# Two gate banks taken in turn by the steps of a GRU, and the next step's biases and inputs placed directly behind the state's products

## The chip, the cores and the metric

The kernel runs on one core of a Trainium2 chip. The metric is the device time of one execution in microseconds (us); lower is better. The kernel before takes 2220.88 us (median of 3 runs, 2220.83 to 2221.25). "PE" is TensorE (matrix products), "ACT" is ScalarE, "DVE" is VectorE, "POOL" is GpSimd and "SP" is SyncE, which issues most DMA transfers. A "bank" is one of the eight PSUM banks that PE writes and ACT and DVE read.

## The reference

Four layers update `x` of shape (64, 32, 256). The change is in the first two, each a GRU over the 32 time steps followed by a feed-forward network:

```python
def cell(h, x):
    gi = x @ W_ih + b_ih
    gh = h @ W_hh + b_hh
    i_r, i_z, i_n = jnp.split(gi, 3, axis=-1)
    h_r, h_z, h_n = jnp.split(gh, 3, axis=-1)
    r = jax.nn.sigmoid(i_r + h_r)
    z = jax.nn.sigmoid(i_z + h_z)
    n = jnp.tanh(i_n + r * h_n)
    h_new = (1.0 - z) * n + z * h
    return (h_new, h_new)
...
x = x + _L0_ffn_ref(_L0_cond_ref(cond_2048, x, ...), L0_ffn_w_gate_up, L0_ffn_w_down)
x = x + _L1_ffn_ref(_L1_cond_ref(cond_2048, x, ...), L1_ffn_weight1, L1_ffn_weight2, L1_ffn_weight3)
x = x + _L2_ffn_ref(_L2_cond_ref(x, 1, ...), ...)
x = x + _L3_ffn_ref(_L3_cond_ref(x, cond_2048, ...), ...)
```

Layer 0's feed-forward quantizes its input and its hidden rows to 8-bit integers and multiplies with ternary weights (gate and up, `silu(a) * b`, then down). Layer 1's is `silu(x @ w1.T) * (x @ w2.T) @ w3.T` with weights that have gone through a 4-bit format. Layers 2 and 3 (mixture of experts, attention) follow and are not touched.

## The kernel before

The whole kernel is written out instruction by instruction for each engine; an engine works through its own list in that order, and semaphores tie the lists together. Nothing is scheduled by a program: where a line stands in `pe_round`, `act_round`, `dve_round` or in the loops of `phase_layer1` is where it runs.

**One GRU step** (batch 64, width 256; `gru_parts`). The four gate parts of a step stand in one bank, `A`, which is bank 0: the input part of n (columns 0 to 127), r and z (128 to 383), the state part of n (384 to 511); the 256 features lie as two halves of 64 partitions. The pieces of a step are:

- `pe_fill` (L374, L377): two bias products with `start=True`, then four products of the step's input with `W_ih`, which don't need the state. It waits (L372) until DVE has read the bank for the last time in the step before (`n_summed`, L414).
- `pe_step` (L394): four products of the state with `W_hh`, after `h_ready`.
- ACT: sigmoid of r and z (L403), `1 - z` (L405), tanh (L407).
- DVE: `h_n * r` (L412), plus `i_n` (L414), `z * h` (L415), `n * (1-z)` (L418), the new rows (L421).
- `pe_turn` (L383): PE transposes the new rows into bank 1 (`TURN`); ACT copies them out (L399), which makes `h_ready` for the next `pe_step`.

So the chain from step to step is L394, L403, L412, L414, L407, L418, L421, L383, L399, and again L394. This document counts from the start of a step's first L394 and calls L383 "the turn".

**Layer 0** (`phase_layer0`): 16 rounds `g` of two steps, with the feed-forward of earlier rounds laced in. The even step of a round has, on PE, the transpose of the round before's states (L497) and the first half of gate and up (L485: two products into bank 3, two into bank 4) between L394 and `pe_fill`, and behind the turn the transposes L508 and L514. The odd step has L521 and the second half of gate and up before `pe_fill`, and the down products (L533) behind the turn. On ACT the odd step's list after the tanh is: copy L564 (needs L521), the gate's sigmoid L541 (needs the two products of bank 3), the rounding step L571 (1.24 us), and only then L399. The even step's list is L541, then the copies L554 and L558 (of L508 and L514), then L399. On DVE L541 is followed by L580, L585, then by the hidden row's maximum L617 and four small operations, by L594, and then by the next even step's L412. Layer 0's rounds 0 and 1 have no gate and up yet.

**Layer 1** (`phase_layer1`): 32 steps; from step 5 on each step carries three items of a feed-forward list on PE: "up" (eight products, L923) and "down" (four products, L934), in turn. The first item of a step stands between L394 and `pe_fill`, the other two behind the turn. Even steps from step 8 on have a down first, then up and down; odd ones an up first, then down and up. Steps 0 to 4 and 6 have no first item.

Of the kernel before, what the change touches and what calls it, by code (L numbers as in the profile page):

```python
# [10 lines left out]
ALU = mybir.AluOpType  # L11
ACT = mybir.ActivationFunctionType
# [52 lines left out]
def wait(eng, sem, value):  # L65

    if not isinstance(value, int) or value > 0:
        eng.wait_ge(sem, value)  # L68
# [276 lines left out]
def gru_parts(nc, m, layer, c, xT):  # L345


    done = T * layer
    s = Names()
    (s.mm, s.rz_sig, s.z_rest, s.n_tanh, s.n_gated, s.n_summed, s.z_times, s.n_times, s.h_rows, s.h_turned, s.h_ready) = (  # L350
        m.sem("gru_" + k) for k in (
            "mm", "rz_sig", "z_rest", "n_tanh", "n_gated", "n_summed", "z_times", "n_times", "h_rows",
            "h_turned", "h_ready"))
    s.h = [c(KD, 2 * B) for _ in range(2)]
    rows, zc, n, t, zh, e = (c(P) for _ in range(6))
    rz = c(2 * P)
    r, z = rz[:, 0:P], rz[:, P:2 * P]
    A, TURN = m.bank[0:2]
    IN_AT, RZ_AT, HN_AT = slice(0, P), slice(P, 3 * P), slice(3 * P, 4 * P)
    bias = m.gate_bias[layer]  # L360
    by_half = lambda v: v.rearrange("p k (g c n) -> p k c g n", g=3, c=KD)
    wih, whh = by_half(m.wih[layer]), by_half(m.whh[layer])
    half = lambda c0: slice(c0 * B, (c0 + 1) * B)

    def slot(q):

        q %= 4
        return s.h[q // 2][:, :, (q % 2) * B:(q % 2 + 1) * B]

    def pe_fill(eng, step):  # L370

        wait(eng, s.n_summed, done + step)  # L372
        for c0 in range(KD):
            nc.tensor.matmul(A[half(c0), :], m.ones16[0:3, 0:B], bias[:, c0, :, :], start=True, stop=False)  # L374
        for k in range(KD):
            for c0 in range(KD):
                nc.tensor.matmul(A[half(c0), 0:3 * P], xT[:, k, step * B:(step + 1) * B], wih[:, k, c0, :, :],  # L377
                                 start=False, stop=False)

    def pe_turn(eng, step):  # L380

        eng.wait_ge(s.h_rows, done + step + 1)
        nc.tensor.transpose(TURN[:, 0:P], rows, m.ident).then_inc(s.h_turned, 1)  # L383

    def pe_step(eng, step):

        if step:
            eng.wait_ge(s.h_ready, done + step)
            h = slot(step - 1)
        else:  # L390
            h = m.condT
        for k in range(KD):
            for c0 in range(KD):
                last = nc.tensor.matmul(A[half(c0), P:4 * P], h[:, k, :], whh[:, k, c0, :, :], start=False, stop=k == KD - 1)  # L394
        last.then_inc(s.mm, 1)

    def act_turned(eng, step):
        eng.wait_ge(s.h_turned, done + step + 1)
        nc.scalar.activation(slot(step), TURN[:, 0:P].rearrange("p (k b) -> p k b", k=KD), ACT.Copy).then_inc(s.h_ready, 1)  # L399

    def act(eng, step):
        eng.wait_ge(s.mm, done + step + 1)
        nc.scalar.activation(rz, A[:, RZ_AT], ACT.Sigmoid).then_inc(s.rz_sig, 1)  # L403
        eng.wait_ge(s.rz_sig, done + step + 1)
        nc.scalar.activation(zc, z, ACT.Identity, bias=m.ones[:, 0:1], scale=-1.0).then_inc(s.z_rest, 1)  # L405
        eng.wait_ge(s.n_summed, done + step + 1)
        nc.scalar.activation(n, t, ACT.Tanh).then_inc(s.n_tanh, 1)  # L407

    def dve(eng, step):
        before = rows if step else m.cond_tok  # L410
        eng.wait_ge(s.rz_sig, done + step + 1)
        nc.vector.tensor_tensor(t, A[:, HN_AT], r, ALU.mult).then_inc(s.n_gated, 1)  # L412
        eng.wait_ge(s.n_gated, done + step + 1)
        nc.vector.tensor_tensor(t, t, A[:, IN_AT], ALU.add).then_inc(s.n_summed, 1)  # L414
        nc.vector.tensor_tensor(zh, z, before, ALU.mult).then_inc(s.z_times, 1)  # L415
        eng.wait_ge(s.z_rest, done + step + 1)
        eng.wait_ge(s.n_tanh, done + step + 1)
        nc.vector.tensor_tensor(e, n, zc, ALU.mult).then_inc(s.n_times, 1)  # L418
        eng.wait_ge(s.n_times, done + step + 1)
        eng.wait_ge(s.z_times, done + step + 1)  # L420
        nc.vector.tensor_tensor(rows, zh, e, ALU.add).then_inc(s.h_rows, 1)  # L421

    s.done, s.slot = done, slot
    s.pe_fill, s.pe_turn, s.pe_step, s.act_turned, s.act, s.dve = pe_fill, pe_turn, pe_step, act_turned, act, dve
    return s

# [8 lines left out]
def works(tile):  # L435

    return not isinstance(tile, int) or 0 <= tile < NSUB


def phase_layer0(nc, m, w, x1T):  # L440
# [7 lines left out]
    gru = gru_parts(nc, m, 0, c, m.x0T)  # L448
# [17 lines left out]
    s = Names()  # L466
# [13 lines left out]
    def pe_gate_up(g, p, j):  # L480
        pe = nc.tensor
        wait(pe, s.hid_done, (g - 2) * 2 + j)
        for to, col, done in ((G, j, s.gate_done), (U, 2 + j, s.up_done)):
            for k in range(KD):
                last = nc.tensor.matmul(to[:, :], qT[p][:, k, :], m.wgT[:, k, col * TILE:(col + 1) * TILE],  # L485
                                        start=k == 0, stop=k == KD - 1)
            last.then_inc(done, 1)

    def pe_round(g, p):
        pe = nc.tensor  # L490
        if works(g):
            gru.pe_step(pe, g * 2)
        if works(g - 1):
            pe.wait_ge(gru.h_ready, g * 2)
            wait(pe, s.hqT_copied, g - 1)
            for k in range(KD):
                last = nc.tensor.transpose(HS[:, k * P:(k + 1) * P], gru.h[(p + 1) % 2][:, k, :], m.ident)  # L497
            last.then_inc(s.h_transposed, 1)
        if works(g - 2):
            pe.wait_ge(s.hqT_copied, g - 1)  # L500
            pe_gate_up(g, p, 0)
        if works(g):
            gru.pe_fill(pe, g * 2 + 1)
            gru.pe_turn(pe, g * 2)
        if works(g - 5):
            pe.wait_ge(s.x1_done, g - 4)
            for k in range(KD):
                last = nc.tensor.transpose(X1[:, k * P:(k + 1) * P], x1[(p + 1) % 2][:, k * P:(k + 1) * P], m.ident)  # L508
            last.then_inc(s.x1_transposed, 1)
        if works(g - 4):  # L510
            pe.wait_ge(s.hid_quant, g - 3)
            wait(pe, s.hidT_copied, g - 4)
            for a in range(F0 // P):
                last = nc.tensor.transpose(HID16[:, a * P:(a + 1) * P], hidq[:, a * P:(a + 1) * P], m.ident16)  # L514
            last.then_inc(s.hid_transposed, 1)
        if works(g):
            gru.pe_step(pe, g * 2 + 1)
        if works(g - 1):
            pe.wait_ge(s.h_quant, g)
            for k in range(KD):  # L520
                last = nc.tensor.transpose(HS16[:, k * P:(k + 1) * P], hq[:, k * P:(k + 1) * P], m.ident16)  # L521
            last.then_inc(s.hq_transposed, 1)
        if works(g - 2):
            pe_gate_up(g, p, 1)
        if works(g):
            if works(g + 1):
                gru.pe_fill(pe, g * 2 + 2)
            gru.pe_turn(pe, g * 2 + 1)
        if works(g - 4):
            pe.wait_ge(s.hidT_copied, g - 3)  # L530
            wait(pe, s.x1T_copied, g - 4)
            for a in range(F0 // P):
                last = nc.tensor.matmul(X1[:, 0:D], hidT[p][:, a, :], m.wdT[:, a, :], start=a == 0, stop=a == F0 // P - 1)  # L533
            last.then_inc(s.down_done, 1)
# [342 lines left out]
def phase_layer1(nc, m, x1T, x2T, load_next):  # L877
# [4 lines left out]
    gru = gru_parts(nc, m, 1, c, x1T)  # L882
# [9 lines left out]
    s = Names()  # L892
# [45 lines left out]
    def pe_items(pe, todo):  # L938
        for i in todo:
            if i % 2 == 0 and i // 2 < CHUNKS:  # L940
                pe_up(pe, i // 2)
            elif i % 2 == 1 and i // 2 >= LAG:
                pe_down(pe, i // 2 - LAG)

    with nc.Block() as block:
        @block.tensor
        def _(pe):
            pe.wait_ge(m.ld_gru1, 48)
            gru.pe_fill(pe, 0)
            for t in range(LAST + 1):  # L950
                todo = list(items(t))
                if t < T:
                    gru.pe_step(pe, t)
                    pe_items(pe, todo[:1])
                    if t + 1 < T:
                        gru.pe_fill(pe, t + 1)
                    gru.pe_turn(pe, t)
                    pe_items(pe, todo[1:])
                else:
                    pe_items(pe, todo)  # L960
# [1624 lines left out]
```

## Time and profile before

| | |
|---|---|
| median of the timed runs | 2220.88 us |
| the profiled execution | 2213.49 us |
| its span in the trace | 2211.8 us |
| mean granted PE clock | 0.904 of full speed |
| layer 0's 32 steps and the down of their last tiles start in | 67.9 to 266 us |
| layer 1's 32 steps | 387.2 to 578.6 us |
| PE busy over the span | 1772.4 us (80%) |
| DVE, ACT busy | 1261.4 us (57%), 742.0 us (34%) |

The page gives shares over the whole kernel, but the change touches two stretches of together 390 us. Those are to be read by themselves: for each piece of a step, when it starts after the step's first product, and what the engine that starts it was doing until then. A timeline row gives start, duration, engine, line, operation, names and count, and in brackets how long the engine was idle before and which instruction ended that wait.

### The profile page before, as it was taken

The page shows a single profiled execution, that of the slowest core. Times are in us where ns is not written, and L with a number is a line of the kernel's source. Part 1 is how long each engine was busy: PE and PEld are TensorE (multiplying, and loading weights), DVE is VectorE, ACT ScalarE, POOL GpSimd, SP SyncE. Part 2 cuts the span into 40 slices and gives each one's busy share as a digit, 9 for nine tenths or more (in the row PEclk, how much of TensorE's full clock was granted, in tenths as well). Part 3 has the DMA queues.
Part 4 walks back from the last instruction along what each step waited for, and adds up shares of the span by engine and source line. Part 5 has one row for each costly group of instructions (what it writes and reads, how often), then busy time and mean ns, then how long its engine had stood idle before and what let it go on. Part 6 is the DMA issues. An engine that isn't in the chain of part 4 may idle for free. (4 is left out here: it accounts for less than half of the span.)

```text
span 2211.8 us, 28990 instructions
## 1 busy us (share of the span) xinstructions
PE 1772.4 (80%) x9724; PEld 1249.5 (56%) x9740; DVE 1261.4 (57%) x2750; ACT 742.0 (34%) x1761; POOL 66.0 (3%) x81
## 2 busy tenths in 40 slices
PE   1788720899857999999599998999979944999992
PEld 1333310355516877778276666667634433999991
DVE  6577779355665766667776665666643231333332
ACT  1254511344321444444254433444422211232220
POOL 0000000000000000000000000000000023000005
PEclk7899955999976999999899999999999956999996
DMA  5000000000143311212400000000042021111103
GB/s 148 29 1 1 1 13 0 11 1 1 54 117 101 102 39 48 51 34 47 130 1 1 1 1 2 1 1 1 1 164 103 0 105 66 33 33 33 34 31 119
DMA packets 65390, 91.82 MB, mean 42 GB/s; under 512 B 4865, under 2 KB 44423, under 8 KB 65014
## 3 DMA queue, kind: packets, MB, share of 16 engines
q1 hardware_dynamic: 61682, 81.83, 12.3%
q0 software_dynamic: 3072, 8.39, 1.2%
q8 instruction: 60, 0.98, 0.2%
q10 hardware_dynamic: 532, 0.25, 0.1%
q14 instruction: 44, 0.36, 0.1%
HBM read 73.44 MB, written 17.02 MB: 41 GB/s over the span
## 5 line engine op out<-in xcount | busy, mean ns | idle before, releaser
L1102 PE MATMUL bank<-tail_parts 128*128 128x512 f32 x2592 | 622.8, 399 | 48.7 <-DVE tail_parts L1509 17.4
L1102 PEld LDWEIGHTS bank<-tail_parts 128*128 128x128 f32 x2592 | 487.4, 191 | 163.7 <-issue 47.6
L1093 ACT ACTIVATE tail_parts<-arena 128x512 fp32r<-128x512 f32 (+1 forms) x241 | 125.4, 554 | 177.5 <-DVE arena L1524 138.8
L2371 ACT ACTIVATE arena<-bank,arena 128x128 f32<-128x128 f32 x312 | 89.3, 369 | 207.8 <-PE bank L2345 106.8
L2345 PE MATMUL bank<-arena,tail_experts 128*128 128x128 f32 x1248 | 145.7, 275 | 0.0
L2345 PEld LDWEIGHTS bank<-arena,tail_experts 128*128 128x128 f32 x1248 | 142.5, 192 | 0.1
L1726 PE MATMUL bank<-arena 128*128 128x512 f32 x256 | 123.2, 607 | 8.6 <-DVE arena L1871 8.6
L1800 ACT ACTIVATE arena<-bank 32x128 f32<-32x128 f32 x256 | 68.8, 269 | 161.2 <-PE bank L1752 156.4
L394 PE MATMUL bank<-arena 128*64 128x384 f32 x512 | 98.4, 505 | 20.2 <-ACT arena L399 20.2
L2395 DVE COPY tail_experts<-arena 128x2048 f32 x39 | 47.8, 1227 | 107.4 <-PE bank L2345 107.4
L1786 ACT ACTIVATE arena<-bank,arena 128x512 f32<-128x512 f32 x128 | 87.9, 689 | 57.4 <-PE bank L1102 52.4
L377 PE MATMUL bank<-arena 128*64 128x384 f32 x512 | 99.5, 510 | 0.0
L412 DVE TENSOR_TENSOR arena<-bank,arena 128x128 f32<-128x128 f32 x64 | 18.6, 290 | 128.3 <-ACT arena L403 128.3
L1093 DVE CAST tail_parts<-arena 128x256 fp32r<-128x256 f32 (+3 forms) x168 | 56.1, 334 | 57.4 <-PE bank L1102 57.3
L1529 DVE TENSOR_TENSOR tail_parts<-arena,tail_parts 128x512 fp32r<-128x512 f32 x80 | 55.4, 692 | 55.9 <-ACT tail_parts L1093 55.9
L1502 DVE TENSOR_TENSOR tail_parts<-arena,tail_parts 128x512 fp32r<-128x512 f32 x81 | 56.1, 692 | 54.6 <-ACT tail_parts L1093 49.7
L2389 DVE COPY tail_experts<-arena 128x1024 f32 x39 | 27.1, 694 | 103.0 <-PE bank L2334 56.9
L1901 DVE STREAM_TRANSPOSE arena<-arena 32x128 f32<-32x128 f32 x256 | 77.5, 303 | 8.5
L2334 PEld LDWEIGHTS bank<-arena,tail_experts 128*128 128x128 f32 x624 | 77.2, 195 | 5.4 <-issue 2.7
L2334 PE MATMUL bank<-arena,tail_experts 128*128 128x128 f32 x624 | 77.9, 279 | 2.8 <-ACT arena L2371 2.3
L2355 PE MATMUL bank<-arena 128*128 x312 | 77.8, 392 | 0.0
L1715 PE MATMUL bank<-arena 128*128 128x128 f32 x512 | 68.8, 277 | 10.7 <-DVE arena L1901 10.4
(317 smaller groups left out, 2561.9 us busy)
## 6 DMA issues: line engine op xcount, KB each, us to landing
arena<-router_weights SPq DMA_DIRECT2D x32, 512.0 KB, 4.9
arena<-in_L_ffn_W_dram SPq DMA_DIRECT2D x16, 512.0 KB, 11.2
arena<-in_L_ffn_W_dram SPq DMA_DIRECT2D x8, 1024.0 KB
arena<-in_L_cond_qkv_w_dram SPq DMA_DIRECT2D x1, 6144.0 KB, 23.1
slot_inputs<-arena SPq DMA_DIRECT2D x2, 2496.0 KB, 18.1
arena<-slot_inputs SPq DMA_DIRECT2D x39, 128.0 KB, 2.0
slot_outputs<-arena SPq DMA_DIRECT2D x39, 128.0 KB, 1.7
arena<-in_x_dram SPq DMA_DIRECT2D x2, 1024.0 KB, 10.8
```

The lines of the kernel that those rows point to most:

```text
L377: nc.tensor.matmul(A[half(c0), 0:3 * P], xT[:, k, step * B:(step + 1) * B], wih[:, k, c0, :, :], start=False, stop=False)
L394: last = nc.tensor.matmul(A[half(c0), P:4 * P], h[:, k, :], whh[:, k, c0, :, :], start=False, stop=k == KD - 1)
L1093: return nc.scalar.activation(high, x, ACT.Copy) if by_act else nc.vector.tensor_copy(high, x)
L1102: last = nc.tensor.matmul(to, w(a, k), x(b, k), start=start and k == 0 and i == 0, stop=stop and k == chunks - 1 and i == 2)
L1715: last = nc.tensor.matmul(four(PV)[:, h, :], v_[g % 2][:, j, h * DH:(h + 1) * DH], probT[a % 2][:, h, :], start=True, stop=True)
L1726: last = nc.tensor.matmul(O[k][:, :], m.out_w[g * HG + h][:, k * P:(k + 1) * P], heads_out[g % 2][:, h, :], start=g == 0 and h == 0, stop= ...
L1786: nc.scalar.activation(to[g % 2][:, j, :], QKV[i][:, :], ACT.Identity, bias=m.biasA[:, b:b + 1]).then_inc(s.qk_out, 1)
L1901: v.transpose(probT[i][block_of(b), :, block_of(b)], prob[i][block_of(b), :, :]).then_inc(s.turned_out, 1)
L2334: last = nc.tensor.matmul(UP[:, a * P:(a + 1) * P], w1[:, k, a * P:(a + 1) * P], xT[:, k, :], start=k == 0, stop=k == KD - 1)
L2345: last = nc.tensor.matmul(MID[:, a * P:(a + 1) * P], w2[:, k, a * P:(a + 1) * P], h1T[1 - p][:, k, :], start=k == 0, stop=k == HC - 1)
L2355: last = nc.tensor.matmul(DOWN[:, 0:D], h2T[p][:, k, :], m.e3_w3[:, bass.ds(e, 1), k, :].rearrange("p e n -> p (e n)"), start=False, stop= ...
L2371: nc.scalar.activation(to[:, a, :], of[:, a * P:(a + 1) * P], ACT.Gelu, bias=m.biasB[:, bass.ds(e * HC + (at + a), 1)]).then_inc(out, 1)
```

## The change

Bank 2, free in these two layers, becomes a second gate bank: even steps use bank 0, odd steps bank 2. `pe_fill` for a step then needs only that the step two before it has been read, and it is called directly behind `pe_step` in both layers, ahead of whatever stood between.

```diff
-    A, TURN = m.bank[0:2]
+    gates, TURN = (m.bank[0], m.bank[2]), m.bank[1]
...
     def pe_fill(eng, step):
 
-        wait(eng, s.n_summed, done + step)
+        A = gates[step % 2]
+        wait(eng, s.n_summed, done + step - 1 if step > 1 else 0)
...
     def pe_step(eng, step):
...
+        A = gates[step % 2]
...
-        nc.scalar.activation(rz, A[:, RZ_AT], ACT.Sigmoid).then_inc(s.rz_sig, 1)
+        nc.scalar.activation(rz, gates[step % 2][:, RZ_AT], ACT.Sigmoid).then_inc(s.rz_sig, 1)
...
-        nc.vector.tensor_tensor(t, A[:, HN_AT], r, ALU.mult).then_inc(s.n_gated, 1)
+        nc.vector.tensor_tensor(t, gates[step % 2][:, HN_AT], r, ALU.mult).then_inc(s.n_gated, 1)
...
-        nc.vector.tensor_tensor(t, t, A[:, IN_AT], ALU.add).then_inc(s.n_summed, 1)
+        nc.vector.tensor_tensor(t, t, gates[step % 2][:, IN_AT], ALU.add).then_inc(s.n_summed, 1)
...
         if works(g):
             gru.pe_step(pe, g * 2)
+            gru.pe_fill(pe, g * 2 + 1)
...
             pe_gate_up(g, p, 0)
         if works(g):
-            gru.pe_fill(pe, g * 2 + 1)
             gru.pe_turn(pe, g * 2)
...
         if works(g):
             gru.pe_step(pe, g * 2 + 1)
+            if works(g + 1):
+                gru.pe_fill(pe, g * 2 + 2)
...
             pe_gate_up(g, p, 1)
         if works(g):
-            if works(g + 1):
-                gru.pe_fill(pe, g * 2 + 2)
             gru.pe_turn(pe, g * 2 + 1)
...
                     gru.pe_step(pe, t)
-                    pe_items(pe, todo[:1])
                     if t + 1 < T:
                         gru.pe_fill(pe, t + 1)
+                    pe_items(pe, todo[:1])
                     gru.pe_turn(pe, t)
```

PE's list in a full round of layer 0, before (the odd step first, then the even one; L374 and L377 are `pe_fill`, L383 the turn, L485 gate and up):

```order
L394 MATMUL bank0<-arena 64x384 x4
L521 MATMUL bank5<-arena 128x128 x2
L485 MATMUL bank3<-arena 128x512 x2
L485 MATMUL bank4<-arena 128x512 x2
L374 MATMUL bank0<-arena 64x512 x2
L377 MATMUL bank0<-arena 64x384 x4
L383 MATMUL bank1<-arena 128x128
L533 MATMUL bank7<-arena 128x256 x8
L394 MATMUL bank0<-arena 64x384 x4
L497 MATMUL bank5<-arena 128x128 x2
L485 MATMUL bank3<-arena 128x512 x2
```

The same place in the changed kernel (its lines are one to four higher: L396 is `pe_step`, L375 and L378 `pe_fill`, L384 the turn, L487 gate and up, L525 and L500 the transposes):

```order
L396 MATMUL bank2<-arena 64x384 x4
L375 MATMUL bank0<-arena 64x512 x2
L378 MATMUL bank0<-arena 64x384 x4
L525 MATMUL bank5<-arena 128x128 x2
L487 MATMUL bank3<-arena 128x512 x2
L487 MATMUL bank4<-arena 128x512 x2
L384 MATMUL bank1<-arena 128x128
L535 MATMUL bank7<-arena 128x256 x8
L396 MATMUL bank0<-arena 64x384 x4
L375 MATMUL bank2<-arena 64x512 x2
L378 MATMUL bank2<-arena 64x384 x4
L500 MATMUL bank5<-arena 128x128 x2
```

The fill has moved ahead of the transposes and of gate and up in both steps, and writes the other bank; nothing else on PE changes place, and the lists of ACT and DVE keep their order.

PE's list in layer 1 before, an even step (down first) and the head of the odd one behind it:

```order
L394 MATMUL bank0<-arena 64x384 x4
L934 MATMUL bank7<-hidden_parts_49,tail_recurrent 128x256 x4
L374 MATMUL bank0<-arena 64x512 x2
L377 MATMUL bank0<-arena 64x384 x4
L383 MATMUL bank1<-arena 128x128
L923 MATMUL bank5<-tail_recurrent 128x256 x8
L934 MATMUL bank7<-hidden_parts_49,tail_recurrent 128x256 x4
L394 MATMUL bank0<-arena 64x384 x4
L923 MATMUL bank3<-tail_recurrent 128x256 x8
L374 MATMUL bank0<-arena 64x512 x2
```

The same place in the changed kernel (L925 is the up, L936 the down):

```order
L396 MATMUL bank0<-arena 64x384 x4
L375 MATMUL bank2<-arena 64x512 x2
L378 MATMUL bank2<-arena 64x384 x4
L936 MATMUL bank7<-hidden_parts_49,tail_recurrent 128x256 x4
L384 MATMUL bank1<-arena 128x128
L925 MATMUL bank5<-tail_recurrent 128x256 x8
L936 MATMUL bank7<-hidden_parts_49,tail_recurrent 128x256 x4
L396 MATMUL bank2<-arena 64x384 x4
L375 MATMUL bank0<-arena 64x512 x2
L378 MATMUL bank0<-arena 64x384 x4
L925 MATMUL bank3<-tail_recurrent 128x256 x8
```

The down of the even step and the up of the odd step now stand between the fill and the turn.

## Rows read from the trace of the kernel before

**Rows 1.** Windows; length; PE, PEld, DVE, ACT, POOL busy; PE clock, DMA share, GB/s.
```profile
67.91:266.00 198.09, 166.90 (x980) 69.85 (x994) 138.86 (x381) 93.81 (x208) 0.00 (x0) 0.99 0.03 9
...
387.00:578.60 191.60, 176.12 (x1070) 95.26 (x1071) 95.79 (x314) 77.21 (x235) 0.00 (x0) 0.98 0.01 4
```

**Rows 2.** Timeline, layer 0, a step without gate and up: start, duration, [idle before].
```profile
86.91 1.51 PE L394 MATMUL bank<-arena 128*64 128x384 f32 x8 [0.37 <-ACT arena L399]
...
88.88 0.29 DVE L412 TENSOR_TENSOR arena<-bank,arena 128x128 f32<-128x128 f32 x1 [1.87 <-ACT arena L403]
...
89.55 0.40 PE L374 MATMUL bank<-arena 3*64 3x512 bf16 x2 [0.91 <-DVE arena L414]
...
91.32 0.33 PE L383 MATMUL bank<-arena 128*128 128x128 f32 x1
91.69 0.28 ACT L399 ACTIVATE arena<-bank 128x128 f32<-128x128 f32 x1 [1.58 <-PE bank L383]
...
92.02 1.51 PE L394 MATMUL bank<-arena 128*64 128x384 f32 x8 [0.37 <-ACT arena L399]
```

**Rows 3.** Timeline, layer 1's last step, which has no fill.
```profile
574.55 1.52 PE L394 MATMUL bank<-arena 128*64 128x384 f32 x8
...
578.26 0.33 PE L383 MATMUL bank<-arena 128*128 128x128 f32 x1 [1.05 <-DVE arena L421]
```

**Rows 4.** PE's timeline, layer 1, an even and an odd step.
```profile
446.27 1.51 PE L394 MATMUL bank<-arena 128*64 128x384 f32 x8
447.72 0.74 PE L934 MATMUL bank<-hidden_parts,tail_recurrent 128*128 128x256 f32 x4
448.92 0.40 PE L374 MATMUL bank<-arena 3*64 3x512 bf16 x2 [0.46 <-DVE arena L414]
...
450.70 0.33 PE L383 MATMUL bank<-arena 128*128 128x128 f32 x1
...
451.82 0.64 PE L934 MATMUL bank<-hidden_parts,tail_recurrent 128*128 128x256 f32 x4
452.38 1.51 PE L394 MATMUL bank<-arena 128*64 128x384 f32 x8
...
455.03 0.40 PE L374 MATMUL bank<-arena 3*64 3x512 bf16 x2
```

**Rows 5.** Timeline, layer 0, an odd step's first rows.
```profile
183.79 1.51 PE L394 MATMUL bank<-arena 128*64 128x384 f32 x8 [1.28 <-ACT arena L399]
...
185.35 0.81 PE L485 MATMUL bank<-arena 128*128 128x512 bf16 x3
```

**Rows 6.** Timeline, the same odd step's rest, and the even step behind it.
```profile
186.89 0.68 ACT L541 ACTIVATE arena<-bank,arena 128x512 f32<-128x512 f32 x1
...
188.59 0.27 ACT L399 ACTIVATE arena<-bank 128x128 f32<-128x128 f32 x1
...
189.34 1.51 PE L394 MATMUL bank<-arena 128*64 128x384 f32 x8
...
191.93 0.28 DVE L412 TENSOR_TENSOR arena<-bank,arena 128x128 f32<-128x128 f32 x1
...
192.59 0.40 PE L374 MATMUL bank<-arena 3*64 3x512 bf16 x2 [0.51 <-DVE arena L414]
...
194.37 0.33 PE L383 MATMUL bank<-arena 128*128 128x128 f32 x1
...
196.64 1.51 PE L394 MATMUL bank<-arena 128*64 128x384 f32 x8 [1.28 <-ACT arena L399]
```

**Rows 7.** Timeline behind layer 0's last step, where L541 waits for L485.
```profile
272.28 1.04 PE L485 MATMUL bank<-arena 128*128 128x512 bf16 x4 [1.16 <-DVE arena L585]
272.98 0.69 ACT L541 ACTIVATE arena<-bank,arena 128x512 f32<-128x512 f32 x1 [1.43 <-PE bank L485]
```

**Rows 8.** PE's timeline, layer 1's first step and the fill behind it.
```profile
390.42 2.67 PE L394 MATMUL bank<-arena 128*64 128x384 f32 x8
...
394.23 0.40 PE L374 MATMUL bank<-arena 3*64 3x512 bf16 x2 [1.13 <-DVE arena L414]
```

## The prediction

> **What bounds the kernel now.** I read three views in this order. First the busy time by stretch: the 32 steps of layer 0 take about 198 us with PE busy 167, those of layer 1 take 192 us with PE busy 176, both at a granted clock of 0.98 to 0.99 [rows 1]. So the change touches 390 us, in which PE has some 47 us to spare; that is all a better order on PE could give at most. Then the timeline of one bare step, to see what the chain from step to step is made of. Last the timelines of the two kinds of loaded steps, since the chain is another in each.
>
> All times below count from the first product of a step. In a bare step DVE's first operation starts at 1.97 (88.88 - 86.91), the fill waits for DVE and starts at 2.64, the turn starts at 4.41 (91.32 - 86.91), and the next step at 5.11 [rows 2]. The turn has no idle bracket: PE was in the fill until then, 1.77 long (91.32 - 89.55). What the turn needs was ready earlier. The last step of layer 1 has no fill, and its turn starts at 3.71, released by DVE's last operation L421 [rows 3]. So a bare step wastes 0.71, and from L412 to the earliest turn it is 3.71 - 1.97 = 1.74. From the turn to the next step it is 0.70 (92.02 - 91.32).
>
> In layer 1's loaded steps PE's list itself is the bound. The even step shows one idle time, 0.46 ahead of the fill, with its turn at 4.43 (450.70 - 446.27); the odd step shows none [rows 4]. The 12 or so pairs from step 8 to 31 all read like this one, 6.1 us a step.
>
> In layer 0's full rounds the chain changes hands. The odd step lasts 5.55 (189.34 - 183.79), the even one 7.30 (196.64 - 189.34), together 12.85 [rows 5, 6]. In the even step the turn comes at 5.03, and 2.27 later the next step starts, because ACT copies L508's and L514's results before it gets to L399.
>
> **The change, part by part.** No operation is added or removed, only a second bank is used and 62 fills (each six products in the program) stand earlier on PE. The fill's wait now asks for a sum two steps old, which every step has behind it; I cost it at nothing. PE writes one bank while ACT and DVE read another. The nearest rows for that are today's products into other banks beside the sigmoid, which show no lengthening in either direction, so I take nothing here too.
>
> *Layer 1, bare steps (0 to 4 and 6).* The fill runs from 1.45 to 1.45 + 1.77 = 3.22, beside sigmoid and DVE, and the turn starts at 3.71 in place of 4.41 or 4.43. Gain 0.71 each, for steps 1, 2, 3, 4 and 6: 3.6. Step 0 is apart: its products run at half clock (2.67 for what takes 1.51), and the next fill, at 394.23, is back at 0.40, the full-clock value [rows 8, 2]. Moved up behind those products, it starts at about 393.0, inside a stretch whose clock may still be low. Bounds: 0.7 gained if the clock rises first; if the whole fill runs at the low clock it lasts 2 x 1.6, ends at 396.2 and 0.1 or so is lost. I take 0.4.
>
> *Layer 1, even steps from 8 on.* Behind the state's products come the fill (1.78: 450.70 - 448.92) and the down (0.56: 452.38 - 451.82) [rows 4]. They end at 1.45 + 1.78 + 0.56 = 3.79; the rows of the new state are ready for a turn at 3.71. The turn thus starts at 3.79 in place of 4.43: 0.64 each, twelve times (8, 10, ... 30) is 7.7. What is late next is PE itself, with no idle left. The up and the down behind the turn need 1.68 (452.38 - 450.70), more than the 0.70 that the state needs, so nothing new waits there.
>
> *Layer 1, odd steps.* The up takes 455.03 - 452.38 - 1.45 = 1.20; 1.45 + 1.78 + 1.20 = 4.43, as before [rows 4]. Nothing.
>
> Layer 1: 3.6 + 0.4 + 7.7 = 11.7 gained.
>
> *Layer 0, steps 0 to 3.* There is at most a pair of transposes between fill and turn; 1.45 + 1.77 + 0.3 is under 3.71. Gain 0.7 each: 2.8 [rows 2, 3].
>
> *Layer 0, odd steps of the loaded rounds.* This is the part that costs. Gate and up now stand behind the fill. L485 started at 1.56 (185.35 - 183.79) and will start at 3.34. Two of its four products later ACT can take L541: the delay is 0.70 (272.98 - 272.28) [rows 5, 7], so L541 starts at 4.04. Before, ACT got to it at 3.10 (186.89 - 183.79), just behind the tanh. ACT's list does not change: L541, L571, then L399, which started 1.70 behind L541 (188.59 - 186.89). It will start at 5.74, and the next step 0.33 after L399 (92.02 - 91.69), at 6.07 in place of 5.55 [rows 6, 2]. PE is not the bound any more: its turn starts near 4.2. Loss: 0.52.
>
> *Layer 0, the even steps behind them.* DVE's L580 to L594 follow L541, and the next even step's L412 stands behind them. It started 5.04 after L541 (191.93 - 186.89) [rows 6], so it will start at 4.04 + 5.04 = 9.08 of the odd step, that is at 3.01 of the even one (before: 2.59). The turn can start 1.74 later, at 4.75. PE is ready: its work ahead of the turn was 5.03 less 0.51 idle = 4.52. So the turn moves from 5.03 to 4.75, and with the 2.27 behind it the step ends at 7.02 in place of 7.30. Gain: 0.28.
>
> A round thus goes from 12.85 to 13.09, 0.24 longer. Rounds 2 to 4 lack some of the work but have the same pair of waits; I count them alike: 13 rounds (2 to 14) cost 3.1, and the even step of the last round gains 0.3. Layer 0: 2.8 - 3.1 + 0.3 = 0, within the bounds below.
>
> Bounds for a round: if the even step gives nothing back and adds DVE's delay of 0.42 instead, it costs 0.52 + 0.42 = 0.94, or 12 us over 13 rounds; if L541's delay were absorbed and only PE's idle time and 0.21 of the odd step's turn were won, a round would gain 0.72, or 9 us. The rows name every link of the 0.24, so I take that.
>
> **The sum.** 11.7 + 0 = 11.7 us less. The profiled execution took 2213.49 us for a span of 2211.8; it would be 2201.8 with a span of 2200.1. The timed median is 7.4 above the profiled execution, and I carry that over: 2220.9 - 11.7 = 2209.2 us.
>
> **The rivals.**
>
> A: the gate chain of layer 0 costs its upper bound, because the even step's end hangs on more than the turn. For it speaks that DVE is busy 139 of 198 us there [rows 1] and that L412 already stood in a queue; against it, that L399 follows the turn's own successors. 13 x (0.94 - 0.24) = 9.1 more: 2218.
>
> B: layer 1's 0.46 of idle time only moves: with PE's list full, a product of the feed-forward waits for its operand instead. For it speaks that ACT and DVE hand back to PE within one or two steps; against it, that in both steps PE waits for nothing else now. Then the 7.7 is missing: 2217.
>
> C: layer 0's gate chain is absorbed. 13 x (0.72 + 0.24) = 12.5 better: 2197. Against it stands ACT's fixed list.
>
> D, slower: PE's clock. In layer 0's odd step PE gets a new pause of about 0.7 ahead of the next step (PE's work ends near 5.35, the step starts at 6.07), and another follows the even turn. If the granted clock falls to its half level there, the 1.5 of L394 takes 2.7 [rows 8, 2] and the fill and gate and up grow alike; the odd step's path to L541, 4.04, becomes about 7, the even step's 4.75 about 8: some 6 us a round. It decides from two such rounds on, and from three the kernel is slower; with half of the rounds it would be 2209 + 7 x 6 = 2251. Against it: the clock stayed at 0.98 to 0.99 with 15 us of PE idle in layer 1 and 31 in layer 0 [rows 1]. The Trainium skill has a rule for this ("TensorE: Matmul & The Clock Gate", the section on psum-queue depth-cycling): a kernel that cycled through PSUM banks in each iteration paused briefly so often that the clock went up and down between its two levels. By that rule layer 0 would lose as in D; no row here has two gate banks in turn, so it only keeps D alive.
>
> E: the change doesn't do what it says, the fill still waits for the current sum. The order shows the fill in its new place; only its wait value could do this: 2221.
>
> **How the numbers follow.** Forecast 0.73, with a range of its own from 2206 to 2212.5 (a round of layer 0 between 0 and 0.45, step 0 of layer 1 between its bounds). A 0.09, B 0.08, C 0.03, D 0.04, E 0.03. A measurement of this kernel tells about 0.2%, 4.4 us, from no change, so faster means under 2216.4. That holds for the forecast, for C and for half of B and a little of A: 0.81. Within 0.2%: the rest of A and B, and E: 0.14. Slower: D and a worse A: 0.05. The range takes in the forecast's and reaches towards B on one side: 2205 to 2216.
>
> **What would show it.** Layer 1 even steps: turn at 3.8 and no idle time on PE from step 8 to 31; pairs of 11.6 in place of 12.2. Bare steps of 4.4. Layer 0 odd steps: L541 with an idle time before it that L485 ends, at 4.0; steps of 6.1. Even steps: L412 at 3.0 behind L594, steps of 7.0. Layer 0's steps together about as long as before, layer 1's shorter by 11 to 12. I am wrong if layer 0 is longer by over 4 us, if in layer 1 a product waits for ACT or DVE, or if the clock in either stretch is under 0.95.

## The result, and the profile after

| | before | changed |
|---|---|---|
| median of the timed runs | 2221.07 us (4 runs, 2220.83 to 2221.91) | 2198.49 us (4 runs, 2195.90 to 2202.88) |
| the profiled execution | 2213.49 us | 2198.88 us |
| its span | 2211.8 us | 2197.2 us |
| layer 0, first fill to last step's first product | 67.91 to 260.89 = 192.98 | 68.57 to 262.42 = 193.85 |
| layer 1, the same | 387.24 to 574.55 = 187.31 | 389.04 to 561.38 = 172.34 |

The ratio over all runs, the profiled ones included, is 0.9907, interval 0.9883 to 0.9930 (the two medians alone give 0.9898): faster, since the interval lies clear of 1, but the forecast of 2209.2 with its range of 2205 to 2216 did not hold the time. The two profiled executions differ by 14.6 us, the timed medians by 22.6. These are two questions: why the recurrences gained 14.1 and not 11.7, and what the other 8 are. Two single executions among the experiments below, one of 5900.81 us in experiment 3 and one of 2446.20 us (granted clock 0.744) in experiment 4, are left out of all medians and ratios as slow runs whose cause is not known.

Windows of the changed kernel over the two recurrences (columns: stretch, length, busy time and count of PE, PEld, DVE, ACT, POOL, granted clock, DMA share, GB/s), the counterpart of [rows 1]:

```profile
68.50:266.00 197.50, 164.32 (x971) 70.14 (x985) 137.51 (x378) 96.73 (x206) 0.00 (x0) 0.98 0.03 9
389.00:566.00 177.00, 171.78 (x1075) 95.60 (x1076) 96.38 (x316) 79.68 (x237) 0.00 (x0) 0.98 0.01 4
```

In layer 1 PE is now busy 172 of 177 us; the 15 us of idle time are down to 5. In layer 0 it is much as it was: 33 us of idle time where there were 31. The granted clock is 0.98 in both.

PE's timeline of the changed kernel, layer 1, an odd step and the even one behind it, the counterpart of [rows 4] (start, duration, engine, line, names, count, [idle before]):

```profile
448.05 1.51 PE L396 MATMUL bank<-arena 128*64 128x384 f32 x8
449.49 0.40 PE L375 MATMUL bank<-arena 3*64 3x512 bf16 x2
...
451.27 1.22 PE L925 MATMUL bank<-tail_recurrent 128*128 128x256 f32 x8
452.33 0.27 PE L384 MATMUL bank<-arena 128*128 128x128 f32 x1
452.36 0.71 PE L936 MATMUL bank<-hidden_parts,tail_recurrent 128*128 128x256 f32 x4
...
453.94 1.51 PE L396 MATMUL bank<-arena 128*64 128x384 f32 x8
...
457.74 0.27 PE L384 MATMUL bank<-arena 128*128 128x128 f32 x1
```

No row has an idle bracket. The idle time of 0.46 ahead of the even step's fill is gone. The even step's turn (L384) comes 3.80 after its first product (457.74 - 453.94; forecast 3.79). The odd step's comes at 4.28 (452.33 - 448.05; forecast 4.43) and the odd step lasts 5.89, where it was to stay at 6.1.

Timeline of the changed kernel, layer 0, an odd step and the even one behind it, the counterpart of [rows 5, 6] (L543 is the gate's sigmoid, before L541; L619 the hidden maximum):

```profile
183.97 1.51 PE L396 MATMUL bank<-arena 128*64 128x384 f32 x8 [1.28 <-ACT arena L401]
...
187.31 1.03 PE L487 MATMUL bank<-arena 128*128 128x512 bf16 x4
...
187.99 0.69 ACT L543 ACTIVATE arena<-bank,arena 128x512 f32<-128x512 f32 x1
188.17 0.27 PE L384 MATMUL bank<-arena 128*128 128x128 f32 x1
...
189.71 0.26 ACT L401 ACTIVATE arena<-bank 128x128 f32<-128x128 f32 x1
190.03 0.20 PEld L396 LDWEIGHTS bank<-arena 128*64 128x64 f32 x4 [0.99 <-ACT arena L401]
...
190.29 1.22 DVE L619 TENSOR_REDUCE arena<-arena 128x1 f32<-128x1024 f32 x1
...
193.04 0.28 DVE L414 TENSOR_TENSOR arena<-bank,arena 128x128 f32<-128x128 f32 x1
...
194.77 0.33 PE L384 MATMUL bank<-arena 128*128 128x128 f32 x1 [0.23 <-DVE arena L423]
...
197.05 0.54 PE L396 MATMUL bank<-arena 128*64 128x384 f32 x2 [1.28 <-ACT arena L401]
```

From 183.97: L543 at 4.02 (forecast 4.04), L401 at 5.74 (5.74), the next step at 6.06 (6.07). From 190.03: L414 at 3.01 (3.01), the turn at 4.74 (4.75), the next step at 7.02 (7.02). The pair is 13.08, forecast 13.09. Here every link was read rightly.

### The profile page after: what moved, and what is told of

It reads as the page before. It is cut to its first block and busy times, and to the rows that moved or that the text cites. A ratio compares the mean times of both kernels' runs of the same rounds, so it can differ in the third digit from the quotient of the medians.

```text
span 2197.2 us, 28989 instructions
## 1 busy us (share of the span) xinstructions
PE 1764.7 (80%) x9724; PEld 1248.8 (57%) x9740; DVE 1261.7 (57%) x2750; ACT 747.2 (34%) x1761; POOL 65.9 (3%) x81
## 3 DMA queue, kind: packets, MB, share of 16 engines
q1 hardware_dynamic: 61682, 81.83, 12.3%
## 5 line engine op out<-in xcount | busy, mean ns | idle before, releaser
L396 PE MATMUL bank<-arena 128*64 128x384 f32 x512 | 99.4, 509 | 29.4 <-ACT arena L401 29.4
L378 PE MATMUL bank<-arena 128*64 128x384 f32 x512 | 99.5, 510 | 0.0
L414 DVE TENSOR_TENSOR arena<-bank,arena 128x128 f32<-128x128 f32 x64 | 18.5, 290 | 102.1 <-ACT arena L405 102.1
```

## The experiments

Three batches, each with the kernel before on the same chip. "Layer 0" and "layer 1" below are the stretches of the first table, and their sum is "the recurrences". Those of the kernel before add up to 380.3 us in one profile and 380.0 in another.

**1. The kernel before against itself.** No edit.

> The kernel before, unchanged, profiled once more. Open is where 8 of the 22.6 us come from: the two profiled executions differ by 14.6 us (2213.49 and 2198.88), the timed medians by 22.6. Theory 1 (nothing but the recurrences was changed, and the profiled execution of before was a quick one): times of 2221, a profiled execution near 2221, the same 189.8 us from layer 0's first to its last step and 187.3 us in layer 1 up to its last step, and the missing 7 us in a stretch that the change doesn't touch. Rival (the timed executions differ from profiled ones by a fixed amount): profiled at 2213.5 again beside times of 2221.

Measured: 2220.33 us over 10 runs (2215.20 to 2223.56) beside 2220.14 over 13 (2213.39 to 2224.04), ratio 1.0003, interval 0.9989 to 1.0017. Its profiled span is 2218.2 where the first was 2211.8. The recurrences are equal in the two (192.79 and 187.23), so the 6.4 us lie elsewhere. In the attention stage, 568.2 us long in the one and 573.7 in the other, the granted clock differs. Windows of the kernel before, first profile:

```profile
1374.83:1384.83 10.00, 8.30 (x49) 5.81 (x48) 5.95 (x19) 3.96 (x9) 0.00 (x0) 1.00 0.02 5
1424.83:1434.83 10.00, 9.96 (x66) 6.66 (x66) 7.80 (x24) 3.37 (x8) 0.00 (x0) 1.00 0.00 1
```

and of the same kernel, second profile:

```profile
1374.83:1384.83 10.00, 8.04 (x40) 5.74 (x39) 4.36 (x14) 3.17 (x8) 0.00 (x0) 0.83 0.02 5
1424.83:1434.83 10.00, 8.43 (x39) 5.10 (x40) 6.20 (x18) 2.77 (x7) 0.00 (x0) 0.83 0.00 0
```

At 1.00 PE ran at 2.4 GHz throughout; at 0.83 about a third of the window was at 1.2 GHz. The same instructions, one time with such a stretch and another time without. (The second profile is some us late by then, so the windows do not hold exactly the same instructions; the clock column is what counts.) So single executions of one kernel scatter by some 5 us to each side, and the three timed runs of the kernel before, 0.4 us apart, did not tell this.

**2. Two banks, old order.** All fills go back to their old places; the second bank and the looser wait stay.

```diff
             gru.pe_step(pe, g * 2)
-            gru.pe_fill(pe, g * 2 + 1)
...
+            gru.pe_fill(pe, g * 2 + 1)
             gru.pe_turn(pe, g * 2)
...
                     gru.pe_step(pe, t)
+                    pe_items(pe, todo[:1])
                     if t + 1 < T:
                         gru.pe_fill(pe, t + 1)
-                    pe_items(pe, todo[:1])
```

> The changed kernel with every fill back in its old place; only the two banks and the looser wait stay. Theory 1: in layer 0 the gate chain is not delayed (L541 near 3.1, odd steps 5.55), and the even steps lose only PE's 0.51 of idle time (7.30 to 6.79): a pair of 12.3 where the changed kernel has 13.07, so layer 0 some 9 us shorter than in the changed kernel (about 181 us from first to last step). In layer 1 the even steps are 5.47 as in the changed kernel, but the odd ones stay at 6.10, because the turn stands behind the fill again and its weight load is not pulled ahead: about 175.5 us up to the last step in place of 172.3. Rival for the odd steps (the 0.21 came from the removed wait, not from the order): 5.89 here too. Sum by theory 1: about 2198 less 9 plus 3, 2192.

Measured: 2193.15 us (4 runs, 2188.68 to 2197.20), ratio 0.9886, interval 0.9858 to 0.9914; layer 0 is 182.60 us, layer 1 174.74. It is the second bank, with the looser wait, that gives the gain, and in layer 0 the new order gives 11 us of it away. Its timeline, layer 0, an odd and an even step:

```profile
176.93 1.51 PE L396 MATMUL bank<-arena 128*64 128x384 f32 x8 [1.28 <-ACT arena L401]
...
178.50 1.03 PE L487 MATMUL bank<-arena 128*128 128x512 bf16 x4
...
180.04 0.68 ACT L543 ACTIVATE arena<-bank,arena 128x512 f32<-128x512 f32 x1
...
182.36 1.51 PE L396 MATMUL bank<-arena 128*64 128x384 f32 x8
...
186.81 0.33 PE L384 MATMUL bank<-arena 128*128 128x128 f32 x1
...
189.09 0.54 PE L396 MATMUL bank<-arena 128*64 128x384 f32 x2 [1.28 <-ACT arena L401]
```

Gate and up start at 1.57 and L543 at 3.11, as before the change [rows 5, 6]; the even step's turn comes at 4.45 because the fill ahead of it no longer waits. The pair is 12.16 (5.43 and 6.73) against 12.85 before and 13.08 changed: the bank gives 0.69 a pair, the order costs 0.92. The expected pair was 12.3. That the odd step too came out 0.12 shorter is a wait that PE's own row does not show: before, the load row of its fill (L374 at 186.43) waited 0.55 for DVE's L414 and the fill started 2.64 after the first product; here it starts at 2.52, and no DVE instruction ends the pause of that row.

Its PE timeline in layer 1, an even step and an odd one:

```profile
441.08 1.52 PE L396 MATMUL bank<-arena 128*64 128x384 f32 x8
...
446.66 1.51 PE L396 MATMUL bank<-arena 128*64 128x384 f32 x8
448.10 1.22 PE L925 MATMUL bank<-tail_recurrent 128*128 128x256 f32 x8
449.25 0.40 PE L375 MATMUL bank<-arena 3*64 3x512 bf16 x2
...
452.70 0.54 PE L396 MATMUL bank<-arena 128*64 128x384 f32 x2
```

Even 5.58, odd 6.04, the pair 11.62; before it was 12.22 (446.27 to 458.49), changed it is 11.33. So two thirds of layer 1's gain in full pairs is the bank, one third the order. The even step was expected at 5.47 and is 0.11 longer, so there too the order has a share; the rival for the odd step, 5.89 without the new order, is out.

**3. Old order in layer 0 only.** Experiment 2 with layer 1's three lines left as in the changed kernel.

> Layer 0 with the two banks and the fills in their old places, layer 1 as in the changed kernel. Theory 1: layer 0 as in banks_only (181 us), layer 1 as in the changed kernel (172.3 us): some 9 to 10 us below the changed kernel, about 2189. Rival (the order in layer 0 does not matter, the gate chain is hidden): 2198, the same as the changed kernel.

Measured: 2187.82 us (3 runs, 2186.49 to 2188.14), ratio 0.9867, interval 0.9838 to 0.9896; layer 0 182.50, layer 1 171.11. That is theory 1, to within 2 us.

**4. The same, and the state's copy first on ACT.** In layer 0's even step the copy that the next step waits for (L399 before, L401 changed) goes ahead of the two copies of the transposes.

```diff
         if works(g - 2):
             act_gate(g, p, 0)
+        if works(g):
+            gru.act_turned(act, g * 2)
         if works(g - 5):
...
         if works(g):
-            gru.act_turned(act, g * 2)
             gru.act(act, g * 2 + 1)
```

> As l0_old_l1_new, and on ACT the even step's copy of the turned state (L399) stands ahead of the two copies L554 and L558. Theory (ACT's fixed list is what ends the even step): the turn at 4.5, the next step 0.70 later at 5.2 in place of 6.8, the odd step unchanged at 5.55: pairs of 10.8, 1.5 less in each of 11 full rounds, so about 2172. Rival (DVE, busy 9.9 us a pair, becomes the bound, since L412 queues behind L580 to L594): pairs of 11.5 to 12, 2180 to 2185.

Measured: 2175.84 us (3 runs, 2174.38 to 2179.51), ratio 0.9811, interval 0.9783 to 0.9840; layer 0 is 169.71. Its timeline, layer 0, one round (even step, odd step) and the odd step of the next round:

```profile
178.04 1.51 PE L396 MATMUL bank<-arena 128*64 128x384 f32 x8
...
183.41 1.51 PE L396 MATMUL bank<-arena 128*64 128x384 f32 x8
...
185.49 1.04 PE L487 MATMUL bank<-arena 128*128 128x512 bf16 x4 [0.35 <-DVE arena L588]
...
189.36 1.51 PE L396 MATMUL bank<-arena 128*64 128x384 f32 x8
...
194.73 1.51 PE L396 MATMUL bank<-arena 128*64 128x384 f32 x8
...
196.30 1.04 PE L487 MATMUL bank<-arena 128*128 128x512 bf16 x4
...
200.18 1.51 PE L396 MATMUL bank<-arena 128*64 128x384 f32 x8
```

No step waits for ACT any more: the L396 rows have lost their brackets. Rounds come in two kinds that alternate. The first is 11.32 (5.37 and 5.95): its gate and up wait 0.35 for DVE's L588. The next is 10.82 (5.37 and 5.45), without that wait. The mean is 11.07 a pair. So the expected 10.8 came in every second round, and in the others DVE is the bound, as the rival has it, though not with its 11.5 to 12.

**5. The changed kernel again.** No edit, in the batch of experiments 6 to 8.

> The changed kernel once more, timed in more rounds. Single executions of before, unchanged, lie between 2213.4 and 2224.0 us, though its 64 recurrent steps take the same 380.0 us in both profiles; what differs is a number of short stretches at half clock in the attention stage. Theory 1 (the recurrences alone make the difference, 14 to 17 us, and the rest of the first 22.6 was scatter of that stage): a ratio of 0.992 to 0.994. Rival (the change moves the later stages into a better alignment too, 22 us): 0.990.

Measured: 2201.65 us (6 runs, 2197.12 to 2206.35) beside 2216.82 (11 runs, 2209.35 to 2228.20), ratio 0.9933, interval 0.9907 to 0.9959. Layer 0 is 192.61, layer 1 172.15: 15.4 us less than before, and 15.2 between the medians. The interval still overlaps that of the first timing.

**6. The rounding step behind the state's copy.** In layer 0's odd step of the changed kernel, ACT's 1.23 us rounding step (L573 there) moves behind L401. If L543 and L573 were all that delays the pair, this should win; if DVE's list sets it, nothing changes.

```diff
             gru.act_turned(act, g * 2 - 1)
+        if works(g - 4):
+            act.wait_ge(s.hid_recip, g - 3)
...
+            nc.scalar.activation(hidr, hid[p], ACT.Identity, bias=m.round, ...)
...
             act_gate(g, p, 1)
-        if works(g - 3):
...
-            nc.scalar.activation(hidr, hid[(p + 1) % 2], ...)
```

> The changed kernel with ACT's rounding step L571 moved behind the copy of the turned state (L399) in layer 0; nothing is left out. Theory 1 (two paths run from the late L541: ACT's to the next even step, and DVE's L580 to L594 to L412, and DVE's alone sets the pair): the odd step falls from 6.07 to about 5.4, but L412 comes as far behind L541 as before, so the even step grows from 7.02 to 7.7 and the pair stays at 13.07. Rival (ACT's path is what costs): pairs of 12.4 to 12.5.

Measured in one execution: 2206.13 us; layer 0 is 201.05 against 192.6 to 193.9. Its PE timeline in layer 0:

```profile
185.65 2.83 PE L396 MATMUL bank<-arena 128*64 128x384 f32 x8 [1.28 <-ACT arena L401]
...
192.47 1.51 PE L396 MATMUL bank<-arena 128*64 128x384 f32 x8
...
197.99 0.33 PE L384 MATMUL bank<-arena 128*128 128x128 f32 x1 [1.00 <-DVE arena L423]
...
200.26 1.51 PE L396 MATMUL bank<-arena 128*64 128x384 f32 x8 [1.28 <-ACT arena L401]
...
205.54 1.51 PE L396 MATMUL bank<-arena 128*64 128x384 f32 x8
```

The pair from 192.47 takes 7.79 and 5.28, together 13.07: the odd step has lost its wait and the even step has got all of it back, since its turn waits for DVE. That is what the chain over DVE says. But layer 0 as a whole is 7 us longer, by another cause: PE now pauses 1.00 and 1.28 us in every even step, and in five rounds the clock fell, as at 185.65, where L396 took 2.83 in place of 1.51 (granted clock 0.50 from 185.6 to 188.5). The odd steps of those rounds take 6.66 to 6.86 in place of 5.28, together 7.5 us. The granted clock over layer 0 is 0.94, where it is 0.98 in the changed kernel. Whether the whole kernel is slower, one execution does not say: the changed kernel's own runs go from 2195.90 to 2210.95.

**7. Half of the hidden maximum.** DVE's L619 of the changed kernel reads the first 512 of its 1024 columns, which leaves half of that maximum out; the list of every engine stays.

```diff
-            nc.vector.tensor_reduce(b[:, 0:1], hid[p], AX.X, ALU.max, ...)
+            nc.vector.tensor_reduce(b[:, 0:1], hid[p][:, 0:TILE], AX.X, ALU.max, ...)
```

> The changed kernel with L617, the maximum over a hidden row, taken over the first 512 of its 1024 columns, which leaves half of that maximum out: DVE's path from L541 to the next L412 is 0.5 us shorter. Theory 1 (DVE's path sets the pair until PE does): the turn of the even step moves from 4.7 to PE's 4.4, the odd step stays at 6.07, the pair falls to 12.7 to 12.8. Rival (ACT's path sets it): 13.07, unchanged.

Measured in one execution: 2200.33 us; layer 0 is 188.53, 5.3 us less than in the changed kernel's first profile. Its timeline:

```profile
180.57 1.51 PE L396 MATMUL bank<-arena 128*64 128x384 f32 x8 [1.28 <-ACT arena L401]
...
186.62 1.51 PE L396 MATMUL bank<-arena 128*64 128x384 f32 x8 [0.71 <-ACT arena L401]
...
189.10 0.28 DVE L414 TENSOR_TENSOR arena<-bank,arena 128x128 f32<-128x128 f32 x1
...
190.97 0.27 PE L384 MATMUL bank<-arena 128*128 128x128 f32 x1
...
193.19 0.54 PE L396 MATMUL bank<-arena 128*64 128x384 f32 x2 [1.28 <-ACT arena L401]
```

The odd step keeps its 6.05, the even one falls from 7.02 to 6.57: L414 comes 0.53 earlier (2.48 after the first product), and the turn is then at PE's own time, 4.35, with no wait ahead of it. The pair is 12.62 (expected 12.7 to 12.8). Taking time from DVE alone shortens the even step, until PE becomes the next bound. DVE's list behind L543 is thus shown to set the changed kernel's even turn.

**8. Two banks, old order, again.**

> Two banks, every fill in its old place, once more beside the changed kernel. Theory 1: ratio to before 0.2% below that of the changed kernel's, since its recurrent steps take 357 us against 366, so about 0.989; rival (the order matters more than the banks): above the changed kernel's.

Measured: 2196.20 us, ratio 0.9901, interval 0.9875 to 0.9927; layer 0 182.77, layer 1 174.96. The medians of this batch put it 5.5 us under the changed kernel, the recurrences 7.0.

**9 to 11. The changed kernel and the two best, on one chip.** The kernels of 5, 3 and 4 once more, five rounds each.

> The changed kernel beside the two others on one chip. Theory 1: the recurrences give 14.5 us, a ratio of 0.9935, with an interval of some 0.002 to each side. Rival (there is a gain outside the recurrences that the first timing showed, 22.6 us): a ratio at or under 0.9907.

> Layer 0's fills in their old place with both gate banks kept, layer 1's new order; timed again. Theory 1: layer 0 182.5 us, layer 1 171.1, some 26 us under the kernel before, so a ratio of 0.987 to 0.989 and some 12 us under the changed kernel. Rival (the difference to the changed kernel in the first timing was a draw): a ratio of 0.990 to 0.993, as the changed kernel has.

> Layer 0's fills in their old place, layer 1's new order, the state's copy ahead of the two transposes' copies on ACT in layer 0's even steps; timed again. Theory 1 (the recurrences' gain is steady, the rest of the kernel only scatters): layer 0 169.7 us from its first fill to its last step, layer 1 171.2, together 39 us under the kernel before, so a ratio of 0.981 to 0.984. Rival (part of the first timing's gain was a draw of the stages behind the recurrences): a ratio above 0.985.

Measured, with the kernel before at 2219.51 (11 runs): the changed kernel 2201.29, ratio 0.9929 (0.9906 to 0.9951); the old order in layer 0 2193.99, ratio 0.9887 (0.9866 to 0.9907); with the copy first 2178.89, ratio 0.9821 (0.9797 to 0.9845). In all three theory 1's number lies in the interval. In the first two the edge of the rival's does too (0.9907 in one, 0.990 in the other), so those timings alone don't decide; in the third the rival (above 0.985) is out. The last kernel, at 2175.8 and 2178.9 us in two batches, beats the other two; in this batch its interval does not touch theirs.

All runs together, differences against the kernel before (for the recurrences, against the mean of its two profiles, 380.15):

| kernel | recurrences in its profiles | medians of all runs |
|---|---|---|
| changed | -14.0, -15.4, -15.2 | -19.2 (2200.9, 16 runs; before 2220.1, 49 runs) |
| two banks, old order | -22.8, -22.4 | -24.6 (2195.6, 10 runs) |
| old order in layer 0 only | -26.5, -25.9 | -26.8 (2193.3, 9 runs) |
| and the copy first | -39.3, -38.7 | -42.4 (2177.8, 8 runs) |

The medians lie 0.6 to 4.4 us beyond the mean of each kernel's profiles; what that is comes below.

## Why the prediction was wrong, step by step

**Layer 0, full rounds: right.** 13.08 a pair for 13.09, with each instant in between; experiment 7 shows that DVE's list sets the even turn, experiment 2 that the order is what costs. What I didn't weigh is that the bank alone would have been worth 0.69 a pair there: the 0.24 of loss was a gain and a larger loss, and the sum hid it. Rounds 2 to 4, which were counted like the full ones (0.72 of loss), lost 0.87, but by other steps: 0.31 and 0.92 in round 3, then 0.63 gained and 0.50 lost in round 4. That their sum fits is luck.

**Layer 0, steps 0 to 3: too good by 0.9.** Layer 0 was to come out at 0 and lost 0.87. The first step went from 5.60 to 5.74 and not down by 0.71. In the changed kernel its products ran wholly at the low clock (2.77) where before they had sped up on the way:

```profile
71.75 2.77 PE L396 MATMUL bank<-arena 128*64 128x384 f32 x8
```

Before, they took 1.92 from 71.08. In two other profiles of the changed kernel that first step took 4.50 and 5.74 (layer 0: 192.61 and 193.83), so this term is a draw of when the clock rises, which the forecast left out: where those products ran at the full clock (L396 at 1.53) the step came near the bare 4.41.

**Layer 1, bare steps and step 0: right, 0.2 too small.** Steps 1 to 4 gained 2.84 for 2.84, step 6 0.71 for 0.71. Step 0 gained 0.62 for the 0.4 chosen between the bounds of -0.1 and 0.7: of the fill only its first part ran at the low clock. This too is a draw: the step took 5.66, 5.51 and 4.48 in the three profiles of the changed kernel.

**Layer 1, even steps from 8: right.** 0.67 for 0.64, twelve times.

**Layer 1, odd steps: wrong.** "1.45 + 1.78 + 1.20 = 4.43, as before. Nothing." They gained 0.21 each, steps 5, 7 and 9 to 29 (the stretch ends at step 31's first product), which makes about 2.7 us and is most of what the recurrence terms missed. The sum took durations that came from another order. The end of a group is where the next begins, and that depends on what the next is. In the kernel before, weight loads and then products, around the odd turn:

```profile
455.03 0.10 PEld L374 LDWEIGHTS bank<-arena 3*64 3x64 bf16 x2 [0.20 <-DVE arena L414]
...
456.80 0.14 PEld L383 LDWEIGHTS bank<-arena 128*128 128x128 f32 x1 [0.60 <-issue]
456.81 0.59 PEld L934 LDWEIGHTS bank<-hidden_parts,tail_recurrent 128*128 128x128 f32 x4
...
456.81 0.33 PE L383 MATMUL bank<-arena 128*128 128x128 f32 x1
456.89 0.72 PE L934 MATMUL bank<-hidden_parts,tail_recurrent 128*128 128x256 f32 x4
```

In the changed kernel, the same place:

```profile
452.23 0.14 PEld L384 LDWEIGHTS bank<-arena 128*128 128x128 f32 x1
452.33 0.54 PEld L936 LDWEIGHTS bank<-hidden_parts,tail_recurrent 128*128 128x128 f32 x4
```

Before, the turn stands behind the fill's products; its load begins 0.01 ahead of its product, after 0.60 without a load. Now it stands behind the up, its load begins at 452.23, 0.10 ahead of the product, and the load of the down starts with the product. The turn costs 0.03 (452.33 to 452.36) in place of 0.08, and the up's share is 1.06 (451.27 to 452.33) where it was 1.20 ahead of the fill (453.83 to 455.03). In experiment 2 the up stands ahead of the fill with no wait on PEld's row either and takes 1.15 (448.10 to 449.25):

```profile
449.25 0.10 PEld L375 LDWEIGHTS bank<-arena 3*64 3x64 bf16 x2
```

So 0.05 of the 1.20 was the fill's wait, whose load row has the bracket of 0.20 although PE's own row shows none; 0.09 is the follower, and 0.05 the turn: 0.19 of the 0.21. That a wait on PEld's row can cost PE time is the first thing I had not read (layer 0's odd step has it too, at 0.12, experiment 2); the rows of each place were there before the change.

**The sum: 11.7 where the recurrences gave 14.0 to 15.4.** In the first profile: odd steps about 2.7, even steps 0.3 and layer 1's step 0 0.2 for, the first step of layer 0 0.84 against. The spread to 15.4 is those two first steps. This failed step is one of size: the mechanism (a fill out of PE's way, a late L541 in layer 0) is the one that the traces show, and the odd steps of layer 1, put at nothing, measured 2.7.

**From the recurrences to the median: wrong, and the larger error.** "The timed median is 7.4 above the profiled execution, and I carry that over." The 7.4 us is not an offset of timing against profile: the profiled execution of the kernel before was a quick one of a kernel that scatters from 2209 to 2228 (experiment 1, and the runs beside 5), and in the changed kernel the profiled execution is 0.4 above its median. But this alone did not spoil the number, since the sum comes to the median of before less 11.7, and that median holds (2220.9 for 2220.1 over 49 runs). What failed is that everything outside the recurrences was taken to be equal from run to run, and that the range was made of the bounds of the kernel's steps alone; one profile and three runs said nothing on the scatter. The forecast of 2209.2 is 8.3 above the 2200.9 of 16 runs: 0.8 is the median of before, 3.1 the recurrences (14.9 on average for 11.7), 4.4 the rest, and the first four runs lie another 2.4 lower. With the recurrences put right the forecast would have been 2220.9 - 14.9 = 2206.0, still inside the range; it is the rest that carried the result out of it. The forecast for the profiled execution, 2201.8, is 2.9 above its 2198.88.

**What stays open.** Between the medians of all runs there are 19.2 us, between their means 17.5, in the recurrences 14.0 to 15.4. The remainder, 4.4 or 2.6 us, lies outside the recurrences in stages that the change doesn't touch. There the profiles of the kernel before show 1831.5 and 1838.2 us, those of the changed kernel 1831.0, 1830.6 and 1832.0, those of experiments 2 to 4 and their repeats 1832.5 to 1838.1; the attention stage takes 568.2 and 573.7 before and 566.9 to 569.7 changed. One kernel alone scatters by more than the remainder. Whether the change has a small part in it, these runs can't tell.

**The rivals.** A, B, C and E are out: pairs of 13.08, no moved wait in layer 1, the fill in its place. D, the clock, did not come in the changed kernel: 0.98 in layer 0, although PE pauses 0.71, 0.23 and 1.28 in each pair and two gate banks are used in turn. The rule of the Trainium skill ("TensorE: Matmul & The Clock Gate", the section on psum-queue depth-cycling) is not borne out by this kernel. A clock that goes down and up between its two levels is there one step further on, in experiment 6: with pauses of 1.00 and 1.28 in a round it fell in five rounds. That kernel uses the same two banks, and its pauses add up to nearly the same, 2.28 for 2.22 a round. What differs is where they lie: both in one even step, with 1.0 us of products between them. With one profile of it, that this placement is the cause is the likeliest reading and not shown.

## What to carry over

A double-buffered bank and a new order are two changes: price each by itself, for here the first was worth 23 us, and the second cost 11 in layer 0 and gave 3 in layer 1. Where the list of another engine (ACT's copy behind two others) holds the chain, look there first; moving it was worth 12.8 us here (182.50 to 169.71), more than the order on PE in either layer. A duration of a group is taken from rows with the same neighbours, since 0.2 us in each of 13 steps was more than any other error in the recurrences. Before a forecast is turned into a median, ask how far one execution may lie from it; a profile, and three runs close together, don't say.

## What the hardware showed that I had not expected

A 128x128 weight load starts 0.10 us ahead of its product behind 128-wide products (452.23 and 452.33), but only 0.01 ahead behind the fill's 64-wide ones (456.80 and 456.81), after 0.60 us without a load. The up was 0.09 us cheaper with the turn behind it (1.06) than with the fill behind it (1.15).

The same instructions of the same kernel ran at 1.00 or at 0.83 of the clock in stretches of 10 us from one execution to another, with 5.5 us between two profiles of the attention stage. And rounds of layer 0 with pauses of 1.00 and 1.28 us within one even step lost the clock in five cases (L396 at 2.83 for 1.51), where those with 0.71, 0.23 and 1.28 spread over the round did not.
